# Cross-attention with layer norm: the score maximum in two parts in five of sixteen steps, and a new order in step 0

## The edit

In steps 0, 1, 2, 14 and 15 the maximum is taken in two instructions, over the first 1024 values as soon as the products that write them are done, and over the other 2048 when the scores are complete; a third instruction takes the larger of the two results. The other steps keep one instruction. In step 0 the spread goes ahead of the projection of v on TensorE, and the copy of v goes from ScalarE to VectorE, between the bias and the count of step 0.

```diff
-                early_keys(1, slice(0, 2))
+                early_keys(1, slice(0, 2)).then_inc(s_early, 1)
...
                     project_chunk(Bk, wk, cT_b[0], 1, s_kp)
+                    spread_max(0)
                     pe.wait_ge(s_wv, 16)
                     pe.wait_ge(s_q0, 4)
                     project_v(0, A)
-                    spread_max(0)
                     pe.wait_ge(s_v, 1)
                     project_q(1, A)
...
-                    act.wait_ge(s_vone, 2)
-                    take_v(0, A)
                     exp(0, 0)
...
             def score_max(m):
...
+                if m in PARTED:
+                    dve.wait_ge(s_early, m + 1)
+                    after(dve, s_zero, m - 1)
+                    k = PARTED.index(m)
+                    nc.vector.tensor_scalar(s_copy[m % 2][:, 0:1024], flat[:, 0:1024], SCALE, None,
+                                            ALU.mult, ALU.max, accum_out=gmax_a[k % 2][:, :]).then_inc(s_part, 1)
+                    dve.wait_ge(s_s, m + 1)
+                    nc.vector.tensor_scalar(s_copy[m % 2][:, 1024:SW], flat[:, 1024:SW], SCALE, None,
+                                            ALU.mult, ALU.max, accum_out=gmax_b[k % 2][:, :]).then_inc(s_part, 1)
+                    dve.wait_ge(s_part, 2 * k + 2)
+                    after(dve, s_tr, m - 1)
+                    nc.vector.tensor_tensor(gmax_p[m % 2][:, :], gmax_a[k % 2][:, :], gmax_b[k % 2][:, :], ALU.max).then_inc(s_max, 1)
+                else:
...
                 score_bias(m)
...
+                if m == 0:
+                    dve.wait_ge(s_vone, 2)
+                    dve.wait_ge(s_vp, 1)
+                    nc.vector.tensor_copy(v[0][:, :, :, 0:DH], A[:, :].rearrange("p (t h d) -> p t h d", t=T, d=DH)).then_inc(s_v, 1)
                 score_nonzero(m)
```

More of the change, by code:

```diff
@@ L82, in cross_attention_layer_norm_kernel @@
         one_col, total, count_copy = sb("one_col", [P, 1], BF16), sb("total", [1, 1]), sb("count_copy", [1, 512])
-        gmax_p, bias = two("gmax_p", [P, 1]), two("bias", [P, 1])
+        gmax_p, gmax_a, gmax_b, bias = (two(n, [P, 1]) for n in ("gmax_p", "gmax_a", "gmax_b", "bias"))
         upper, warm = sb("upper", [P, P]), sb("warm", [P, P])
@@ L306, in cross_attention_layer_norm_kernel @@
             "s_warm", "s_odd", "s_late", "s_act_warm", "s_last_o", "s_upper", "s_tri_dve", "s_count", "s_total")
-        s_gamma6, s_beta6 = sems("s_gamma6", "s_beta6")
+        s_gamma6, s_beta6, s_early, s_part = sems("s_gamma6", "s_beta6", "s_early", "s_part")
+        PARTED = (0, 1, 2, M - 2, M - 1)
         s_wq1, s_wk1, s_q0, s_k0, s_q0p, s_k0p, s_oa, s_ob = sems("s_wq1", "s_wk1", "s_q0", "s_k0", "s_q0p", "s_k0p", "s_oa", "s_ob")
@@ L827, in score_max @@
             def score_max(m):
[L828 to L832, removed]
+                flat = s_ps[:, :, :].rearrange("p a n -> p (a n)")
+                if m in PARTED:
[11 more added lines that the diff above has]
+                else:
+                    dve.wait_ge(s_s, m + 1)
+                    after(dve, s_zero, m - 1)
+                    after(dve, s_tr, m - 1)
+                    nc.vector.tensor_scalar(s_copy[m % 2][:, :], flat, SCALE, None,
+                                            ALU.mult, ALU.max, accum_out=gmax_p[m % 2][:, :]).then_inc(s_max, 1)
             def score_bias(m):
```

## The computation

```python
qh = (q @ Wq.T).reshape(B, S, H, dh).transpose(0, 2, 1, 3)   # k and v alike, from the context
scores = jnp.einsum('bhqd,bhkd->bhqk', qh, kh) / math.sqrt(dh)
scores = jnp.where(mask_pad == 0, NEG, scores)
scores = jnp.tril(scores)
scores = jnp.where(scores == 0, NEG, scores)
attw = jax.nn.softmax(scores, axis=-1)
out = jnp.einsum('bhqk,bhkd->bhqd', attw, vh)
out = out.transpose(0, 2, 1, 3).reshape(B, S, E) @ Wo.T + bo
return layer_norm(out + res, gamma, beta)
```

## Baseline

| what | value |
|---|---|
| median of 3 runs | 168.46 us |
| the profiled execution, its own time | 168.49 us |
| its span in the trace | 167.0 us |
| granted TensorE clock, mean | 0.979 |
| TensorE busy | 143.5 us, 86% |
| VectorE busy | 121.6 us, 73% |
| ScalarE busy | 91.1 us, 55% |
| GpSimd busy | 84.0 us, 50% |
| maximum (L831), 16 times | 53.7 us, mean 3353 ns |
| idle of VectorE before L831 | 15.9 us, ended by TensorE's scores |
| chain that ended last | TensorE 70%, VectorE 12%, ScalarE 7%, issue 5%, GpSimd 4% |

### Its profile

The page is one execution under the profiler, slowest core; times in us unless marked ns, Lnnn a source line. Parts: engine busy times, 40 slices in busy tenths (PEclk is TensorE's granted clock), DMA queues, the critical chain, the costliest instruction groups (busy, mean ns, idle before and its releaser), DMA issues.

```text
span 167.0 us, 3270 instructions
## 1 busy us (share of the span) xinstructions
PE 143.5 (86%) x1231; PEld 94.9 (57%) x1231; DVE 121.6 (73%) x187; ACT 91.1 (55%) x123; POOL 84.0 (50%) x128
## 2 busy tenths in 40 slices
PE   7898999996999999999999999999999687638711
PEld 7666656663666666666666666566656465423600
DVE  6157484868685898589858986899688987980693
ACT  3225573757466655955595649573958374642200
POOL 5000508050805084767486648744874587997030
PEclk9999999999999999999999999999999999996995
DMA  4797000500060006001400231012001000011003
GB/s 136 227 256 231 4 0 0 188 4 0 0 192 0 2 2 180 13 22 47 156 33 0 67 134 54 4 63 63 4 0 65 0 4 2 0 63 63 4 0 126
DMA packets 10816, 10.05 MB, mean 60 GB/s; under 512 B 681, under 2 KB 10801, under 8 KB 10801
## 3 DMA queue, kind: packets, MB, share of 16 engines
q1 hardware_dynamic: 10256, 9.58, 18.4%
q10 hardware_dynamic: 544, 0.26, 0.5%
HBM read 7.74 MB, written 2.10 MB: 59 GB/s over the span
## 4 chain that ended last, share of the span: by engine, by line
PE 70%; DVE 12%; ACT 7%; issue 5%; POOL 4%; DVEq 0%; ACTq 0%; POOLq 0%
PE m_ps L482 18%; PE m_ps L551 9%; PE m_ps L500 8%; PE s_ps L510 8%; PE m_ps L579 7%; PE s_ps L516 5%; PE m_ps L558 4%; ACT o_sb L755 3%; PE s_ps L585 3%; ACT prob L748 2%; PE m_ps L564 2%; PE m_ps L571 2%; DVE stats L885 2%; DVE y L880 2%; POOL z L431 2%
## 5 line engine op out<-in xcount | busy, mean ns | idle before, releaser
L831 DVE TENSOR_SCALAR_CACHE_REDUCE s_copy<-s_ps 128x3072 bf16<-128x3072 f32 x16 | 53.7, 3353 | 15.9 <-PE s_ps L510 15.9
L387 POOL TENSOR_SCALAR_AFFINE_SELECT prob<-prob 128x512 f32<-128x512 f32 (+1 forms) x47 | 35.5, 783 | 52.7 <-ACT prob L748 52.7
L748 ACT ACTIVATE prob<-s_ps,bias 128x2048 f32<-128x2048 f32 (+1 forms) x32 | 47.6, 1539 | 4.7 <-DVE bias L837 4.7
L510 PE MATMUL s_ps<-qz,kT_b 32*128 32x256 f32 (+1 forms) x192 | 31.6, 480 | 2.3 <-ACT prob L748 1.7
L842 DVE TENSOR_TENSOR all_nonzero<-s_copy,all_nonzero 128x3072 bf16<-128x3072 bf16 x16 | 28.0, 1747 | 0.0
L510 PEld LDWEIGHTS s_ps<-qz,kT_b 32*128 32x128 f32 x192 | 15.5, 183 | 13.3 <-ACT prob L748 7.6
L516 PE MATMUL s_ps<-qz,kT_b 32*128 32x256 f32 x128 | 22.5, 426 | 0.1
L551 PE MATMUL m_ps<-prob,v 128*32 128x256 f32 x240 | 19.2, 390 | 1.6 <-ACT attnT L760 1.6
L482 PE MATMUL m_ps<-xT_b,wq 128*128 128x256 f32 x64 | 16.8, 405 | 1.9 <-ACT o_sb L755 1.2
L755 ACT COPY o_sb<-m_ps 128x256 f32<-128x256 f32 x30 | 11.2, 373 | 9.7 <-PE m_ps L558 9.6
L500 PE MATMUL m_ps<-wv,cT_b 128*128 128x256 f32 x64 | 15.9, 392 | 0.4 <-ACT o_sb L755 0.2
(11 more groups left out here) (89 smaller groups left out, 175.5 us busy)
## 6 DMA issues: line engine op xcount, KB each, us to landing
xT_b<-in_xT_dram SPq DMA_DIRECT2D x8, 256.0 KB, 3.2
cT_b<-in_cT_dram SPq DMA_DIRECT2D x8, 256.0 KB, 3.7
x_b<-in_x_dram SPq DMA_DIRECT2D x8, 256.0 KB, 2.8
out_dram<-z SPq DMA_DIRECT2D x6, 256.0 KB, 2.1
wv<-in_WvT_dram SPq DMA_DIRECT2D x1, 256.0 KB, 3.0
wo<-in_WoT_dram SPq DMA_DIRECT2D x1, 256.0 KB, 4.9
out_dram<-y SPq DMA_DIRECT2D x1, 256.0 KB, 2.2
out_dram<-y SPq DMA_DIRECT2D x2, 128.0 KB, 2.1
```

The costliest lines, as they stand in the source:

```text
L387: pool.affine_select(out=diag, in_=diag, compare_op=ALU.is_ge, fill=0.0, base=0, pattern=[[0, n] for n in free] + [[1, P]], channel_multip ...
L510: return nc.tensor.matmul(s_ps[:, EARLY_BANK[strip], at:at + (heads.stop - heads.start) * S], kT_b[p][rows, j, 0:P], qz[p][rows, j, heads, ...
L748: nc.scalar.activation(prob[m % 2][:, part], s_ps[:, :, :].rearrange("p a n -> p (a n)")[:, part], ACT.Exp, bias=bias[m % 2][:, :], scale= ...
L831: nc.vector.tensor_scalar(s_copy[m % 2][:, :], s_ps[:, :, :].rearrange("p a n -> p (a n)"), SCALE, None, ALU.mult, ALU.max, accum_out=gmax ...
```

## Measured

The edit cost 1.9% of the run time.

The changed kernel takes 171.63 us, median of 4 runs (171.02 to 172.19), beside 168.38 us for the kernel before (4 runs): a ratio of 1.0194 with a 95% interval of 1.0151 to 1.0238. It is slower. The profiled execution took 172.19 us, its span is 170.6 us. The four runs of the changed kernel are two pairs: 172.16 and 172.19 us with a mean granted clock of 0.952 and 0.953, and 171.02 and 171.10 us with 0.963. The trace is one of the slower pair.

What follows compares the result with a forecast made beforehand. The prediction took TensorE to bound the kernel (86% busy, 70% of the chain of waits) and summed 168.46 + 1.0 (step 0) + 0.35 (step 14) - 0.2 (step 15) to 169.6 us, range 168.7 to 170.6.

Steps and rivals of the forecast that it cites:

- The sum, 168.46 + 1.0 + 0.35 - 0.2: Whole kernel: the time before plus the costs and gain expected in the changed steps, giving 169.6 us.
- the three terms: Expected changes to the kernel's time: +1.0 us in step 0, +0.35 in step 14, -0.2 in step 15.
- Step 0: First step: TensorE idles until the maximum, then spread, v projection, copy and q projection run in series; net about +1.0 us.
- the earlier exponential: After the new order of step 0: scores of step 1 no longer stall on the exponential, returning perhaps 0.4 us.
- Steps 1 and 2: The spread follows TensorE's own products with no idle time, so an earlier maximum releases nothing.
- Step 14: VectorE starts the maximum without a gap; second instruction and combination add about 0.35 us, all on the path.
- Step 15: Maximum comes earlier, but GpSimd's triangle ends TensorE's next wait; worth 0 to -0.4 us, taken as -0.2.

## Looking back

### Why the prediction was wrong

The prediction was 169.6 us (168.7 to 170.6), most likely within 1% of before; the kernel took 171.63, slower by 1.9%. The main cause of the measured loss of 3.25 us is the granted clock of TensorE: in the trace it falls to its lower level (0.50) from 41.7 to 48.5 us, and step 4, which the change doesn't touch, takes 11.64 us instead of 8.75. Its first product of scores takes 1.19 us instead of 0.66, behind the same wait of 1.37 us. With four extra products in that wait the clock stayed at 1.00, step 4 took 8.75, and the changed kernel 169.43 us: 2.2 of the 3.25 us were gone. The same products gave the kernel before 0.5 us by the medians and 0.7 by the ratio, so that 1.5 to 2.2 us may be put down to the clock. The 2.89 us in step 4 belong to one execution, of 172.19 us; two of the four runs took 171.02 and 171.10 us, at a higher mean clock (0.963 instead of 0.952).

- **The sum, 168.46 + 1.0 + 0.35 - 0.2.** This is the step that failed. Its terms are durations of work at full clock; it has no term for a clock that changes in a step whose work stays the same, and the prediction looked at steps 0, 1, 2, 14 and 15 only, so it put step 4 at nothing, where the trace shows 2.89 us. Without the fall, the sum holds within some tenths: 169.6 us was worked out and 169.43 measured with the wait filled, of which 0.5 to 0.7 us may be a gain that the filling brings by itself, as in the kernel before. Read from the traces, the three terms are 0.96, 0.31 and -0.15, together 1.12 us instead of 1.15.
- **Step 0: TensorE has nothing to run until the maximum is complete, then spread, v, copy and q follow in series; net +1.0.** Right in mechanism; the net came out by luck. TensorE stood 1.19 us before the spread and 0.85 before the q projection; from scores to scores step 0 took 9.93 us instead of 8.67, 1.26 more where about 1.4 was worked out. The copy of v on VectorE took 0.69 us (estimate 0.70). From the scores of step 0 to those of step 4 the changed kernel lost 0.96 us, but with step 0 changed alone it was 1.20. So the earlier exponential returned less than 0.1 us by then instead of 0.4, and the other 0.24 us came back only with the two-part maxima in steps 1 and 2, for which the prediction had counted nothing.
- **Steps 1 and 2: an earlier maximum releases nothing.** Wrong by some 0.2 us in step 1, right in step 2 (8.36 us instead of 8.38). Step 1 took 8.15 us instead of 8.38 in the changed kernel, but 8.32 with step 0 changed alone and 8.32 with the two-part maxima alone. From its first scores to its spread it was 5.36 us in the changed kernel, 5.60 before, 5.55 and 5.52 with one half of the change alone: the earlier maximum did bring the spread forward, most where step 0 was changed too.
- **Step 14: two instructions where VectorE has no gap cost 0.35 us.** Right: 9.70 us instead of 9.39. With the two-part maxima in all five steps and the old order of step 0, the whole kernel stood at a ratio of 1.0013 (0.9983 to 1.0044), so this cost is not told from zero in the kernel's time.
- **Step 15: GpSimd's chain sets the end, -0.2.** Right in mechanism; GpSimd's triangle (it zeroes what the causal mask excludes) still ends a TensorE wait of 2.78 us. From the first scores of step 15 to the end of that wait it was 11.76 us before and 11.61 in the changed kernel, a gain of 0.15. The clock covered it: half from 149.9 to 153.3 us before, from 150.9 to 157.8 in the changed kernel, and from step 15 to the end it took 0.35 us longer instead of 0.2 less.

The windows that bear the last point, of the kernel before and of the changed one (window, its length, busy time of PE, PEld, DVE, ACT, POOL with counts, granted clock, DMA share, GB/s):

```profile
150.00:154.00 4.00, 3.86 (x30) 1.48 (x26) 0.00 (x0) 0.43 (x2) 3.55 (x6) 0.59 0.09 31
```

```profile
152.00:157.00 5.00, 4.83 (x37) 2.07 (x38) 0.66 (x3) 1.08 (x3) 4.52 (x8) 0.50 0.07 25
```

Why the fall comes with this change is shown in part. The wait ahead of step 4 is the same in the kernel before and the changed one: 1.37 us without a break, with 0.48 us of waiting shortly before. What differs is how long after the first scores of step 0 it comes. Where the clock fell, the scores of step 4 began 34.57 to 36.81 us after those of step 0: in the changed kernel (34.76), with step 0 changed alone (35.00), and in the kernel before with a bare delay in step 0 of 0.77 or of 3.01 us (34.57 and 36.81). Where it did not, the wait came earlier or was filled: in the kernel before (33.80), with the two-part maxima alone (33.69), and with the four products in the wait (34.76 in the changed kernel). So a later place of the same wait goes with the fall, and the idle TensorE of the new order is not needed for it. But each of these is one execution, and counted from the start of the trace there is no such order: the scores of step 4 begin at 42.05 us in the changed kernel and at 42.10 in the kernel before. That the later place is the cause is therefore not shown.

How often the fall happens is not known either. The mean granted clock of the changed kernel was 0.952 to 0.963 in all of its four runs, that of the kernel before 0.977 to 0.980 in 18 of 25 and in 7 of 13 runs in two series; one of ten runs with the two-part maxima alone showed 0.948. The mean says how long the clock was halved and not in which step: at 0.962 or 0.963 runs of the kernel before took 168.69 to 168.89 us, those of the changed kernel 171.02 and 171.10, and those of the changed kernel with the wait filled 169.70 to 169.88. A bare delay of 0.77 us made the kernel longer by a ratio of only 1.0088, so the delay alone doesn't account for the loss; what else decides stays open.

The Trainium skill, page "TensorE: Matmul & The Clock Gate", section "Part 1: The HAM clock gate (the "warmup" mystery)", says that the array's clock has two states, 1.2 and 2.4 GHz, set by how busy TensorE has been recently. The trace agrees as to the two levels: the clock is 1.00 or 0.50, and in the changed kernel it falls in a stretch in which TensorE was busy 0.63 of 2 us. The kernel before has the same stretch, also 0.63 of 2 us, without a fall, so that this share alone doesn't decide. The same section says that the monitor runs free of the kernel's start, so that the place where the clock first rises differs between runs of one kernel. Runs of one kernel do differ here: 25 of the kernel before showed mean clocks from 0.961 to 0.980. No run here shows that this is the reason.

### What to carry to other kernels

A change can be charged twice: once as the wait that it adds, and again where the granted clock falls behind another wait of TensorE that had been harmless (here 1.26 us in step 0 and 2.89 in step 4). After any change compare the granted clock window by window, also in steps that were not touched, and where TensorE waits with nothing to do, try a few products there whose result nobody reads, before believing the loss to be work. Cutting an operation in two can pay only where its consumer stands waiting for it and the engine has a gap to start in; where VectorE had no gap, the second instruction and the combination cost 0.28 us here.

### What the runs showed of the hardware that was not expected

Behind a wait of TensorE of no more than 1.37 us, with 0.48 us shortly before it, the clock was halved for 3.4 to 6.8 us in four kernels, and behind the same wait it stayed full in two others. Adding eight instructions whose result nobody reads (1.06 us) made the changed kernel 2.2 us faster.

In step 0 of the changed kernel VectorE's count of nonzero values and GpSimd's triangles overlap, and both take longer than in step 1, where they do not (timeline, changed kernel):

```profile
15.05 3.79 POOL L388 TENSOR_SCALAR_AFFINE_SELECT prob<-prob 128x512 f32<-128x512 f32 x3 [11.91 <-ACT prob L749]
15.16 2.13 DVE L855 TENSOR_TENSOR all_nonzero<-s_copy,all_nonzero 128x3072 bf16<-128x3072 bf16 x1
...
23.14 1.75 DVE L855 TENSOR_TENSOR all_nonzero<-s_copy,all_nonzero 128x3072 bf16<-128x3072 bf16 x1
...
25.30 2.28 POOL L388 TENSOR_SCALAR_AFFINE_SELECT prob<-prob 128x512 f32<-128x512 f32 x3 [6.46 <-ACT prob L749]
```

It is 3.79 us against 2.28 for the triangles and 2.13 against 1.75 for the count. In step 0 of the kernel before, where the two do not overlap either, they take 2.28 and 1.75 us. The rows show that the longer times come with the overlap, and not what causes them. Neither engine bound step 0, so this cost nothing here.
